# Last pair of distance tiles: straight from the tile into the wave's lines, instead of through DRAM

**Profile.** One profiled execution on the slowest core, in us unless ns is written; L12 is line 12 of the kernel. 1 busy time (PEld: TensorE's weight loads), 2 busy tenths in 40 slices (PEclk: granted clock), 3 DMA queues, 4 the chain that ended last, 5 costly groups with the idle time before them and its releaser, 6 DMA issues. The chain is left out here.

```text
span 1384.3 us, 20510 instructions
## 1 busy us (share of the span) xinstructions
PE 1023.3 (74%) x6641; PEld 918.4 (66%) x6641; DVE 888.4 (64%) x2026; ACT 578.3 (42%) x1287; POOL 659.8 (48%) x602
## 2 busy tenths in 40 slices
PE   3667878787787875776407773699999999989950
PEld 2556767677676864665206562699998888888840
DVE  1999999999999984887986553233232333223218
ACT  3668787777868653443405441121111111111100
POOL 5986878878687842000002555434344343434310
PEclk9799999999999996555758885799999999999975
DMA  7544556565655622122030112688888888778719
GB/s 215 177 135 149 164 145 191 144 191 158 186 165 137 195 65 63 31 42 50 32 121 31 39 40 63 233 264 273 272 266 265 253 280 269 244 260 263 235 62 354
DMA packets 163530, 232.60 MB, mean 168 GB/s; under 512 B 34380, under 2 KB 87996, under 8 KB 162656
## 3 DMA queue, kind: packets, MB, share of 16 engines
q1 hardware_dynamic: 145808, 207.79, 48.8%
q0 software_dynamic: 11280, 19.06, 4.1%
q10 hardware_dynamic: 6336, 4.44, 1.0%
HBM read 203.08 MB, written 23.95 MB: 164 GB/s over the span
## 5 line engine op out<-in xcount | busy, mean ns | idle before, releaser
L941 PE MATMUL st_y_ps<-ident,st_hc 128*128 128x128 f32 x2048 | 275.0, 293 | 110.7 <-DVE st_hc L527 110.7
L941 PEld LDWEIGHTS st_y_ps<-ident,st_hc 128*128 128x128 f32 x2048 | 256.9, 204 | 132.8 <-DVE st_hc L527 132.1
L410 POOL TENSOR_TENSOR st_u<-st_dx,codes 128x1024 f32<-128x1024 f32 x128 | 298.6, 2356 | 32.6 <-DVE st_h L519 32.0
L519 DVE TENSOR_TENSOR_SCAN st_h<-st_da,st_u 128x512 f32<-128x512 f32 x256 | 298.4, 1209 | 9.6 <-POOL st_u L410 9.6
L2124 PE MATMUL mo_h<-mo_xt,w 128*128 128x128 f32 (+17 forms) x2048 | 283.6, 290 | 1.9 <-DVE mo_xt L2221 1.9
L2124 PEld LDWEIGHTS mo_h<-mo_xt,w 128*128 128x128 f32 x2048 | 273.4, 194 | 6.4 <-issue 2.5
L2227 DVE TENSOR_TENSOR mo_inter<-mo_silu,mo_h 128x128 f32<-128x128 f32 (+17 forms) x256 | 75.0, 303 | 288.4 <-ACT mo_silu L2198 208.7
L2065 POOL DMA_INDIRECT outs<-mo_o,choice x95 | 93.4, 983 | 239.9 <-DVE mo_o L2238 226.1
L2198 ACT ACTIVATE mo_silu<-mo_h 128x128 f32<-128x128 f32 (+17 forms) x256 | 70.9, 290 | 317.9 <-PE mo_h L2124 224.6
L684 ACT ACTIVATE st_da<-st_delta,st_a_neg 128x510 f32<-128x510 f32 x256 | 172.2, 685 | 64.1 <-DVE st_h L519 57.1
L527 DVE TENSOR_TENSOR st_hc<-st_h,st_cps 128x1024 f32<-128x1024 f32 x128 | 153.5, 1200 | 0.0
(11 more groups left out here) (340 smaller groups left out, 1384.1 us busy)
## 6 DMA issues: line engine op xcount, KB each, us to landing
codes<-bc SPq DMA_DIRECT2D x256, 256.0 KB, 3.8
w<-in_L_ffn_w_dram SPq DMA_DIRECT2D x128, 512.0 KB
wo<-in_L_ffn_wo_dram SPq DMA_DIRECT2D x64, 512.0 KB
co_got<-outs SPq DMA_DIRECT2D x16, 512.0 KB, 6.0
wave<-dist SPq DMA_DIRECT2D x16, 274.0 KB
x<-in_x_dram SPq DMA_DIRECT2D x8, 512.0 KB, 8.8
st_cx<-in_ctx_dram SPq DMA_DIRECT2D x8, 512.0 KB, 4.0
dist<-st_dd SPq DMA_DIRECT2D x32, 128.0 KB, 3.7
```

What stands on the lines that cost most here:

```text
L410: nc.gpsimd.tensor_tensor(u_sb[k % URING][:, :, :], dx[p % 2][:, :, :], over_chunks(b_sb[k % BRING]), ALU.mult).then_inc(u_ok, 1)
L519: nc.vector.tensor_tensor_scan(h_sb[k % HRING][:, dh, :], da_ps[dh][:, :], u_sb[k % URING][:, dh, :], 0.0, ALU.mult, ALU.add).then_inc(h_o ...
L941: m = nc.tensor.matmul(y_ps[t // 2][:, t % 2, dh * P:(dh + 1) * P], hc_sb[k % RING][:, dh, t * P:(t + 1) * P], K.ident[:, :], start=False, ...
```

**Timings so far.**

| | before |
|---|---|
| median of 3 runs | 1384.78 us (1382.17 to 1389.52) |
| the profiled execution's own time | 1386.32 us |
| its span in the profile | 1384.3 us |
| PE busy | 1023.3 us (74%) |
| DVE busy | 888.4 us (64%) |
| POOL busy | 659.8 us (48%) |
| ACT busy | 578.3 us (42%) |
| mean granted TensorE clock | 0.869 of full speed |
| DMA, mean over the span | 168 GB/s |

**Computes.**

```python
def _align_one(small, large):
    D = _pairwise_euclidean(small, large)      # 256 x 256, sqrt(max(aa + bb - 2ab, 0))
    R = _dtw_cost(D)                           # R[i,j] = D[i,j] + min(R[i-1,j], R[i,j-1], R[i-1,j-1])
    i_idx, j_idx, valid = _backtrack(R, T_small, T_large)
    contrib = small[i_idx] * valid[:, None].astype(small.dtype)
    return jnp.zeros((T_large, d), dtype=small.dtype).at[j_idx].add(contrib)

x = x + _L0_attn_ref(_layernorm(x, axis=-1), ...)
x = x + _L0_xattn_ref(ctx_1024, _layernorm(x, axis=-1))
x = x + _L0_ffn_ref(_layernorm(x, axis=-1), ...)
```

**Change tried.** The batches of the last pair no longer go through `dist`. A new helper `lay` issues, for one batch of the pair (h) and one direction (z), four transfers, one a segment. Each reads 128 rows of 64 columns (256 bytes a row) of `st_dd` and writes them as 32 KB of one line of `wave`. SyncE's queue issues both directions of batch 0 once its distances are there, and direction 0 of batch 1 after batch 1's; ScalarE's queue issues direction 1 of batch 1, ahead of the load of its Sqrt table. The zeros around the rows are those that `wave` was filled with at the start, so ScalarE also waits for that fill. Four stores and two loads become sixteen transfers; the other seven pairs are as they were.

```diff
@@ -280,6 +280,14 @@
             at = (b * DIRS + z) * WALK
             return K.dist_dram[at:at + SEG * PITCH, :].rearrange("(s r) j -> r s j", r=PITCH)[0:ROWS, :, :]
 
+        def lay(queue, h, z):
+
+            for s in range(SEG):
+                at = (z * SEG + s) * B + 2 * LASTP + h
+                queue.dma_start(K.wave[at:at + 1, s * LAG * SW:(s * LAG + ROWS) * SW],
+                                dd[LASTP % 2][:, 2 * h + z, s * SW:(s + 1) * SW]
+                                ).then_inc(K.wave_in, 16)
+
         @block.sync
         def _(sp):
 
@@ -364,11 +372,12 @@
             store_dist(LASTP - 1, 1)
             for h in range(2):
                 load_wave(LASTP - 1, h)
-            store_dist(LASTP, 0)
-            store_dist(LASTP, 1)
-            for h in range(2):
-                load_wave(LASTP, h)
-            sp.wait_ge(K.wave_in, 16 * B)
+            sp.wait_ge(d_ok, LASTP * 2 + 1)
+            lay(sp, 0, 0)
+            lay(sp, 0, 1)
+            sp.wait_ge(d_ok, LASTP * 2 + 2)
+            lay(sp, 1, 0)
+            sp.wait_ge(K.wave_in, 16 * (B - 2) + 16 * 2 * DIRS * SEG)
 
         @block.gpsimd
         def _(pool):
@@ -830,6 +839,9 @@
                 nc.scalar.activation(st_sb[:, h, :], c_ps[h][:, :], ACT.Copy).then_inc(st_ok, 1)
             take_d(p, 0)
             take_d(p, 1)
+            act.wait_ge(set_up, 1)
+            act.wait_ge(d_ok, p * 2 + 2)
+            lay(act, 1, 1)
             nc.scalar.preload_act_table(ACT.Sqrt)
 
         @block.tensor
```

**Predicted.** Only transfers were taken to bound the stretch, at most 8.9 us at stake; landing 1.6 to 3.2 us earlier, taken as 2, gave 1384.8 - 2.0 = 1382.8 us, with 1378.5 to 1388.5 for eight times in ten.

**Effect.** Change in run time: +0.41%.

| | before | after |
|---|---|---|
| median of 30 runs, same chip | 1386.68 us (1377.36 to 1392.91) | 1392.19 us (1387.29 to 1397.52) |
| ratio | | 1.0041, interval 1.0029 to 1.0054 |
| the profiled execution's own time | 1386.32 us | 1388.32 us |
| span | 1384.3 us | 1386.6 us |
| last pair's first distances in their tile, to the wave's first root | 11.95 us | 14.88 us |

The changed kernel is slower by 0.4% there, 5.5 us between the medians. The profiled execution of it was one of its quicker ones, 2.0 us above the profiled one of before, so the two traces show less than the medians do.

A forecast was written before the change was run, and what follows sets the result against it.

The forecast's parts named there:

- one transfer in series: Between last distances and first root: the change removes one of two serial transfers for the second batch, and adds issues.
- the 2 us forecast: Between last distances and the wave's first root: 2 us saved of at most 8.9 us, all reaching the end.
- ScalarE's table load: On ScalarE, before the wave: the table load slides behind its four issues but still ends before the lines land.
- The sum: Second batch's path to the wave: issues plus landing give 535.9 to 537.5 against 539.1, 1.6 to 3.2 us earlier.
- the last transfer land 3.4 us after its issue started: Direct writes into the wave: copies land 3.4 us after issue, a figure from copies from SBUF to SBUF.
- a nearer row: Second batch's load of before waited 5.3 us after its issue, perhaps because much goes to each of few partitions.
- a danger of the right kind: Single-partition writes served slowly: sixteen in series take 54 us, about 1428 us in all; slower by over 0.5% given 0.11.
- the twelfth issue: On SyncE's queue from 527.67: at 0.44 us an issue the twelfth starts at 532.5, at 0.59 at 534.1.

**Why the prediction was wrong.**

The forecast was 1382.8 us, 2.0 us under before; the changed kernel took 5.5 us more (1392.19 against 1386.68 us, ratio 1.0041, interval 1.0029 to 1.0054). All that the change touches is the time from the last pair's distances, which ScalarE leaves in `st_dd`, to the first root of the stage `wave`; below it is called the stretch, and counted from the first batch's distances.

**Main cause.** The direct writes were slow because two queues wrote at once into the same group of partitions; this made the stretch 3.1 us longer than before (14.9 and 15.6 us in two traces, against 11.95 and 12.25). The lines of one direction lie on four partitions 16 apart, and those of the neighbouring batch right beside them. As the change deals the transfers out, SyncE's queue still writes direction 1 of the first batch when ScalarE's begins with direction 1 of the second, and the two hold each other up: for five microseconds the DMA engines showed a busy share of 1.2 to 1.7 and moved only 22 to 47 GB/s. Three comparisons show that the cause is where the writes go, and which queues go there together:
- with the same transfers sent to 128 partitions of a spare tile instead of single lines, the stretch was 9.5 us, with no slow time in it;
- with all sixteen on one queue, into the lines, it was 12.8 us with the engines a quarter busy, though sixteen issues stood in a row instead of twelve;
- with eight on each queue it was 11.0 us when each queue kept to one direction, and 13.9 us when both wrote lines of the same direction at once.

The rule of the Trainium skill's page "SBUF — State Buffer", in "Door 1: The DMA port swizzle", is that a partition's bits 2 to 4 and bit 6 pick one of 16 DMA ports; by it the lines of one direction share two ports, 6 and 14 for direction 0 and 7 and 15 for direction 1, with lines 32 apart on one port. These runs agree in this: the low rates came where both queues wrote to the same pair of ports, also when no two lines had to be neighbours (13.9 against 11.0 us). The same page of the Trainium skill gives about 27 GB/s a port, by which an estimate for a pair is 54 GB/s; the trace had 22 to 47, so bandwidth alone does not explain it. Nor do the recorded packets seem to measure what a port takes in: with one queue they reached 119 GB/s in a quarter of a microsecond (538.00 to 538.25 us of that trace), above the 54 of a pair. "DMA: Bandwidth & Descriptors", the Trainium skill's page on transfers, says in "Back-pressure in remote DMA" that stalled writes also stall the engine's other queues; it says so of transfers between cores. Here, within one core, no run shows that mechanism. Single issues did stretch from 0.6 us to 1.3 and 1.7 with both queues on the same direction, but also to 1.1 and 1.3 in two forms with the directions apart, and to 1.4 among the `codes` copies of before.

**What held.** The part of the kernel concerned does nothing but transfer, and one transfer in series did go away. Spread over all partitions the sixteen transfers had the wave start 2.6 us sooner than in the mean of before (9.5 against 12.1 us), close to the 2 us forecast. ScalarE's table load did end well ahead of the landing.

**The step that failed.** The sum let the last transfer land 3.4 us after its issue started. That figure came from copies into 16 partitions at a time. In the changed kernel the last of SyncE's twelve took 0.6 us of issue and 6.6 us of waiting until all lines had landed, 7.2 us; this is the mis-sized term, 3.8 us too small. It is the second queue on the same group of partitions that made it so, and not the single partition by itself: with all sixteen on one queue the lines had landed 2.8 us after the last issue began, with the directions apart 4.6 us after it. The prediction also had a nearer row and set it aside: the load of before landed 5.3 us after its issue ended, 5.9 after it began, and the sum with that value gives between 0.7 us sooner and 0.9 us later, so no gain. It named a danger of the right kind, writes into a single partition that are served slowly, but priced it only as sixteen transfers one after another, 43 us; it had no case in which two queues disturb each other and a few microseconds are lost. A smaller error in the same sum: the twelfth issue started 7.2 us after the first, not 4.8 to 6.5, since issues of this kind took 0.60 us each with gaps of 0.05.

The forecast missed by 9.4 us: 1.9 are the median of before, 1384.78 us from 3 runs and 1386.68 from 30; 5.1 are the stretch, 3.1 us longer instead of 2.0 shorter; 2.4 were not found.

**What stays open.** The stretch explains 3.1 of the 5.5 us (0.22%). The other 2.4 us were not found in a place. The whole kernel follows the stretch within one chip more than against before: on the chip where before took 1375.95 us, the changed kernel took 1375.86, the one-queue form 1374.34 and the one with the directions apart 1372.11, in the order of their stretches (15.6, 12.8, 11.0 us), but all three stand 2.3 to 3.6 us better against before than their stretches say. On the chip where before took 1387.98 us, two forms with stretches only 1.0 and 1.8 us longer than before took 4.9 and 4.4 us more. So something of 2 to 4 us and of either sign lies outside the stretch. Part of it may be scatter, since two sets of runs of the kernel before had medians 2.8 us apart on one chip. That the stretch is longer is shown in both traces of the changed kernel; that the change costs 0.4% of the whole kernel is not, beyond the runs in which it was measured. When SyncE's first two groups of four transfers were exchanged, the stretch was still 1.0 us longer than before and the busy share reached 0.79, so some slowing remained with the directions apart, and its cause was not isolated. Before and the changed kernel were traced twice each, every other form once.

**What to carry to other kernels.**

Removing a hop through DRAM does not save its latency if the direct writes, over all queues together, crowd into a few partitions: look at which partitions the transfers in flight at one time write to. Deal transfers out to queues by destination, so that each queue has its own groups of partitions, and not by what happens to be ready; here the same sixteen transfers took 11.0 or 13.9 us by that alone. In these traces a busy share of the DMA engines above 1 together with a low GB/s was the sign of it (a share above 1 at a high rate was not: 1.35 at 281 GB/s before), and a cheap test is to send the same transfers to a spread-out scratch tile.

**What the runs showed of the hardware.**

- Two DMA queues writing 256-byte rows into single partitions moved 22 to 47 GB/s when their lines were of the same direction (busy share 1.2 to 1.7). When their lines were of different directions they moved 96 to 100 GB/s with eight transfers on each queue (0.43 to 0.50), and 111, then 80 and 61 GB/s with twelve and four (0.50, 0.79, 0.61).
- One queue of such transfers kept up with its issue rate: 32 KB every 0.64 us, at a busy share of 0.15 to 0.30.
- A landing is waited for beyond the last recorded packet. Before, the last load had moved its bytes by 535.75 us and was waited for until 539.1, 3.4 us; in the changed kernel it was 3.0 us (537.4 to 540.4), with all on one queue 1.2 us (538.4 to 539.6), with the spread destination 0.3 us (536.0 to 536.3). So it is no fixed time, and not long for single lines as such. What fills it was not tried.
